# Probabilities times values in two blocks per group, and shift rows placed by DMA

**Profiler page.** The page is one execution under the profiler, slowest core; times in us unless marked ns, Lnnn a source line. Parts: engine busy times, 40 slices in busy tenths (PEclk is TensorE's granted clock), DMA queues, the critical chain, the costliest instruction groups (busy, mean ns, idle before and its releaser), DMA issues.

```text
span 667.2 us, 12435 instructions
## 1 busy us (share of the span) xinstructions
PE 617.0 (92%) x3688; PEld 383.9 (58%) x3688; DVE 472.8 (71%) x949; ACT 361.6 (54%) x641; POOL 306.2 (46%) x446
## 2 busy tenths in 40 slices
PE   3588999999999999999999998689999799999993
PEld 3354555656655655565656655356776466666662
DVE  3776767877867867877867878945778855665664
ACT  2056766756656656656656656434455344444441
POOL 5624343633633643643642633524554344554553
PEclk9999999999989989999999999689999999999998
DMA  8311211221121121221121140000110101101001
GB/s 271 86 33 25 48 25 38 36 57 38 32 56 37 34 55 33 38 55 36 34 55 38 33 119 1 0 32 0 33 59 21 48 1 47 49 0 47 16 0 32
DMA packets 20718, 28.35 MB, mean 42 GB/s; under 512 B 4273, under 2 KB 9041, under 8 KB 20561
## 3 DMA queue, kind: packets, MB, share of 16 engines
q1 hardware_dynamic: 20688, 28.00, 17.3%
HBM read 9.11 MB, written 6.29 MB: 23 GB/s over the span
## 4 chain that ended last, share of the span: by engine, by line
PE 71%; DVE 12%; POOL 6%; issue 5%; ACT 4%; DMA 1%; SPq 0%; POOLq 0%; ACTq 0%; DVEq 0%
PE ps_b L470 12%; PE ps_o L486 11%; PE ps_a L437 10%; PE ps_a L397 4%; PE ps_a L399 4%; PE ps_a L398 4%; PE ps_a L440 4%; DVE negmax L933 4%; PE ps_o L397 4%; PE ps_b L615 3%; PE ps_m L496 2%; DVE after L900 2%; PE ps_o L399 2%; PE ps_o L398 2%; POOL rstd L1250 2%
## 5 line engine op out<-in xcount | busy, mean ns | idle before, releaser
L747 ACT ACTIVATE pt<-ps_b 128x512 f32<-128x512 f32 (+1 forms) x352 | 191.7, 558 | 127.9 <-PE ps_b L470 124.1
L933 DVE TENSOR_REDUCE negmax<-ps_a 128x2 f32<-128x1024 f32 (+2 forms) x192 | 196.8, 1040 | 43.6 <-PE ps_a L440 41.5
L470 PE MATMUL ps_b<-qd,km 104*128 104x256 f32 (+3 forms) x512 | 168.3, 388 | 5.5 <-ACT pt L747 4.3
L1367 POOL TENSOR_TENSOR km<-pt,km 128x512 fp32r<-128x512 f32 x72 | 93.2, 1294 | 110.9 <-ACT km L837 109.9
L470 PEld LDWEIGHTS ps_b<-qd,km 104*128 104x128 f32 x512 | 85.1, 195 | 74.7 <-ACT pt L747 37.4
L437 PE MATMUL ps_a<-km,qd 96*128 96x512 f32 (+1 forms) x352 | 115.1, 402 | 9.8 <-DMA km<-qk_split 6.6
L1273 POOL TENSOR_SCALAR_AFFINE_SELECT pt<-pt 64x512 f32<-64x512 f32 x128 | 88.9, 694 | 75.9 <-ACT pt L747 56.1
L486 PE MATMUL ps_o<-pt,vaug 128*32 128x512 f32 (+3 forms) x1024 | 99.1, 462 | 2.3 <-POOL pt L1278 2.3
L830 ACT ACTIVATE pt<-ps_a,b13c 128x512 f32<-128x512 f32 x72 | 49.5, 689 | 81.4 <-PE ps_a L399 80.6
L1167 DVE SCALAR_TENSOR_TENSOR pt<-ps_a,b13c,pt 128x512 f32<-128x512 f32 x64 | 48.0, 750 | 53.3 <-PE ps_b L615 45.1
L437 PEld LDWEIGHTS ps_a<-km,qd 96*128 96x128 f32 x352 | 63.4, 199 | 14.9 <-issue 6.7
(11 more groups left out here) (148 smaller groups left out, 868.2 us busy)
## 6 DMA issues: line engine op xcount, KB each, us to landing
qd<-qk_split SPq DMA_DIRECT2D x32, 128.0 KB
km<-qk_split SPq DMA_DIRECT2D x128, 32.0 KB
qd<-qk_split SPq DMA_DIRECT2D x32, 64.0 KB
km<-qk_split SPq DMA_DIRECT2D x128, 16.0 KB
xfT_kept<-xfs_hi SPq DMA_DIRECT2D x8, 256.0 KB, 2.1
xfT_kept<-xfs_lo SPq DMA_DIRECT2D x8, 256.0 KB, 2.2
xfT_hi<-xfT_kept SPq DMA_DIRECT2D x8, 256.0 KB, 3.1
xfT_lo<-xfT_kept SPq DMA_DIRECT2D x8, 256.0 KB, 3.4
```

Of the source, the lines that this page charges most:

```text
L470: last = nc.tensor.matmul(bank[:, i * width:i * width + width], km[0:ROWS_SHIFTED, g, j, P * k:P * k + P], qd[0:ROWS_SHIFTED, g, 0:width], ...
L747: nc.scalar.activation(pt[:, k, heads[0]:heads[0] + len(heads), T - width:T], src, ACT.Exp).then_inc(exps_done, 1)
L933: nc.vector.tensor_reduce(negmax[:, g % 2, t, heads[0]:heads[0] + len(heads)], src, AX.X, ALU.max, negate=True).then_inc(maxes_done, 1)
L1367: nc.gpsimd.tensor_tensor(h_lo[p % 3], hbuf[p % 3], h_hi[p % 3].bitcast(F32), ALU.subtract).then_inc(h_split, 1)
```

**Old kernel.**

| | before |
|---|---|
| time, median of 3 (range) | 671.97 us (670.59 to 672.33) |
| span of the profiled execution | 667.2 us |
| TensorE busy | 617.0 us, 92% |
| VectorE, ScalarE, GpSimd busy | 71%, 54%, 46% |
| share of TensorE in the chain that ended last | 71% |
| first transposed scores start at | 36.90 us |
| TensorE waiting in 70 to 450 us, largest sum, for ScalarE at L470 | 4.3 us, 10 times |

**Computes.**

```python
q, k, v = (heads(x @ W.T + b) for W, b in ...)        # 16 heads of 8 channels
scores = jnp.einsum('bqhd,bkhd->bhqk', q, k) * attn_scale[0]
scores = jnp.where(mask[None, None], -jnp.inf, scores) # chunks of 64: a query sees keys of its own chunk up to itself, and of later chunks
attn = jax.nn.softmax(scores, axis=-1)
out = jnp.einsum('bhqk,bkhd->bqhd', attn, v).reshape(B, T, C)
return out @ Wo.T + bo
```

**Change tried.** The values of the group before go in two blocks, tiles 3 and 2 together behind the first transposed unit, tiles 1 and 0 together behind the sixth. The shift of the next group, 128 x 32, is transposed by one instruction into the last 128 columns of the bank that unit 7 uses (that unit is 384 columns wide). ScalarE copies these 32 rows to `shift_T` in SBUF ahead of unit 7's exponentials, and SyncE's queue places them in four DMAs, one for each tile of 128 tokens. The banks of the transposed scores alternate by group and unit, as no unit is left out for the shift any more.

```diff
--- before.py
+++ after.py
@@ -60,12 +60,13 @@
 EXP_UNITS = [(3, (0,)), (3, (1,)), (3, (2,)), (3, (3,)), (2, (0,)), (2, (1,)), (2, (2,)), (2, (3,)),
              (1, (0, 1)), (1, (2, 3)), (0, (0, 1, 2, 3))]
 NV = len(EXP_UNITS)
-SHIFT_PLACE = 8
-
-
-def exp_bank(v):
-
-    return v % 2 if v < SHIFT_PLACE else (v + 1) % 2
+SHIFT_UNIT = 7
+SHIFT_DMAS = NT
+
+
+def exp_bank(g, v):
+
+    return (g + v) % 2
 
 
 
@@ -183,6 +184,7 @@
         vraw = sb("vraw", [P, NT, C])
         negmax = sb("negmax", [P, 2, NT, HG])
         shift = sb("shift", [P, NT, 2 * HG])
+        shift_T = sb("shift_T", [NT * 2 * HG, P])
         o_raw = sb("o_raw", [P, G, T])
         rsum = sb("rsum", [P, NT, H])
         oT_hi = sb("oT_hi", [P, T], F32R)
@@ -244,6 +246,7 @@
         scores_ready, maxes_done = sem("scores_ready"), sem("maxes_done")
         shift_hi, shift_split = sem("shift_hi"), sem("shift_split")
         shift_in_psum, shift_placed = sem("shift_in_psum"), sem("shift_placed")
+        shift_evacuated = sem("shift_evacuated")
         st_ready, exps_done, masks_done = sem("st_ready"), sem("exps_done"), sem("masks_done")
         pv_done, o_evacuated = sem("pv_done"), sem("o_evacuated")
         misc_ready, misc_evacuated = sem("misc_ready"), sem("misc_evacuated")
@@ -336,8 +339,16 @@
                     sp.dma_start(km[2 * rows_of + D * j:2 * rows_of + D * (j + 1), g, j, :].bitcast(F32),
                                  qk_split[own, 1, 1, :].bitcast(F32)).then_inc(kq_in[g], 16)
 
+            def place_shift(b, g):
+
+                sp.wait_ge(shift_evacuated, b * G + (g + 1))
+                for t in range(NT):
+                    sp.dma_start(qd[ROWS:ROWS_SHIFTED, g, P * t:P * t + P].bitcast(F32),
+                                 shift_T[2 * HG * t:2 * HG * (t + 1), :]).then_inc(shift_placed, 16)
+
             for g in range(G):
                 place_group(0, g)
+            place_shift(0, 0)
 
             def save_xf(b, number):
 
@@ -357,14 +368,18 @@
                 sp.dma_start(out_dram[:, batch_of(b, NT), :], out_sb).then_inc(stored, 16)
 
             for g in range(G):
+                place_shift(*follower(0, g, True))
                 place_group(1, g)
             with sp.Fori(1, B - 1) as b:
                 for g in range(G):
+                    place_shift(*follower(b, g, True))
                     place_group(b + 1, g)
                 save_xf(b - 1, use_number(b, "xfT"))
             sp.wait_ge(xf_saved, 32 * (B - 2) + 1)
             load_xf(0, 0)
             load_xf(1, 1)
+            for g in range(G - 1):
+                place_shift(*follower(LAST, g, False))
             save_xf(B - 2, use_number(LAST, "xfT"))
             load_xf(2, 0)
             save_xf(LAST, use_number(B, "xfT"))
@@ -442,30 +457,25 @@
                                             start=False, stop=True)
                 last.then_inc(scores_ready, 1)
 
-            def shift_rows(b, g):
-
-                n = b * G + g
-                pe.wait_ge(shift_split, n + 1)
-                if not (isinstance(n, int) and n == 0):
-
-                    pe.wait_ge(exps_done, n * NV + (SHIFT_PLACE - 1 - NV))
-                for t in range(NT):
-                    last = nc.tensor.transpose(ps_b[0][0:2 * HG, P * t:P * t + P], shift[:, t, :], ident)
-                last.then_inc(shift_in_psum, 1)
-
-            def scores_T(b, g, v):
+            def shift_rows(b, g, bank):
+
+                pe.wait_ge(shift_split, b * G + (g + 1))
+                nc.tensor.transpose(ps_b[bank][0:NT * 2 * HG, T - P:T],
+                                    shift[:, :, :].rearrange("p t i -> p (t i)"), ident).then_inc(shift_in_psum, 1)
+
+            def scores_T(b, g, v, shift_of=None):
 
                 k, heads = EXP_UNITS[v]
                 n = b * G + g
                 if v == 0:
-                    pe.wait_ge(shift_placed, n + 1)
-                if v == SHIFT_PLACE + 1 and not (isinstance(n, int) and n == B * G - 1):
-                    pe.wait_ge(shift_placed, n + 2)
-                elif not (isinstance(n, int) and n == 0 and v < 2):
-
-                    pe.wait_ge(exps_done, n * NV + (v if v == SHIFT_PLACE else v - 1))
+                    pe.wait_ge(shift_placed, n * (16 * SHIFT_DMAS) + 16 * SHIFT_DMAS)
+                if not (isinstance(n, int) and n == 0 and v < 2):
+
+                    pe.wait_ge(exps_done, n * NV + (v - 1))
+                if shift_of:
+                    shift_rows(*shift_of, exp_bank(g, v))
                 width = P * (k + 1)
-                bank = ps_b[exp_bank(v)]
+                bank = ps_b[exp_bank(g, v)]
                 for i, j in enumerate(heads):
                     last = nc.tensor.matmul(bank[:, i * width:i * width + width],
                                             km[0:ROWS_SHIFTED, g, j, P * k:P * k + P],
@@ -520,9 +530,10 @@
                             scores(*ahead[m])
 
                     scores_ahead(0)
+                    scores_T(b, g, 0)
                     if has_before:
                         values(*before, 3)
-                    scores_T(b, g, 0)
+                        values(*before, 2)
                     if g == 0 and stage:
                         pe.wait_ge(xn_ready, b + 2)
                         transpose_tiles(use("xT"), xn)
@@ -535,26 +546,21 @@
                     if g == 1 and stage:
                         project_T(use("q"), 0)
                     scores_T(b, g, 2)
-                    if has_before:
-                        values(*before, 2)
                     scores_T(b, g, 3)
                     scores_ahead(2)
                     if g == 1 and tail:
                         o_transposes(b - 1, 3, use("otr3"))
                     scores_T(b, g, 4)
+                    scores_T(b, g, 5)
                     if has_before:
                         values(*before, 1)
-                    scores_T(b, g, 5)
+                        values(*before, 0)
                     scores_ahead(3)
                     if g == 1 and stage:
                         project_T(use("k"), 1)
                     scores_T(b, g, 6)
                     scores_ahead(4)
-                    scores_T(b, g, 7)
-                    if has_before:
-                        values(*before, 0)
-                    if follower(b, g, stage):
-                        shift_rows(*follower(b, g, stage))
+                    scores_T(b, g, SHIFT_UNIT, follower(b, g, stage))
                     if g == 3 and tail:
                         pe.wait_ge(xf_ready, b)
                         transpose_tiles(use("xfT"), xf)
@@ -588,7 +594,7 @@
                 scores(0, 0, u)
             for u in range(NU // 2):
                 scores(0, 1, u)
-            shift_rows(0, 0)
+            shift_rows(0, 0, 1)
             iteration(0, tail=False, stage=True)
             with pe.Fori(1, B - 1) as b:
                 iteration(b, tail=True, stage=True)
@@ -729,11 +735,14 @@
                 nc.scalar.activation(vraw[:, :, :].rearrange("p t c -> p (t c)"), bank_of(number), ACT.Identity
                                      ).then_inc(misc_evacuated, 1)
 
-            def place_shift(b, g):
-
-                act.wait_ge(shift_in_psum, b * G + (g + 1))
-                nc.scalar.activation(qd[ROWS:ROWS_SHIFTED, g, :], ps_b[0][0:2 * HG, :], ACT.Identity
-                                     ).then_inc(shift_placed, 1)
+            def evacuate_shift(b, g, bank):
+
+                n = b * G + g
+                if not (isinstance(n, int) and n == 0):
+                    act.wait_ge(shift_placed, n * (16 * SHIFT_DMAS))
+                act.wait_ge(shift_in_psum, n + 1)
+                nc.scalar.activation(shift_T[:, :], ps_b[bank][0:NT * 2 * HG, T - P:T], ACT.Identity
+                                     ).then_inc(shift_evacuated, 1)
 
             def exponentials(b, g, v):
                 k, heads = EXP_UNITS[v]
@@ -743,7 +752,7 @@
                     act.wait_ge(pv_done, n * NT - k)
                 act.wait_ge(st_ready, n * NV + (v + 1))
                 width = P * (k + 1)
-                src = ps_b[exp_bank(v)][:, 0:len(heads) * width].rearrange("p (h q) -> p h q", q=width)
+                src = ps_b[exp_bank(g, v)][:, 0:len(heads) * width].rearrange("p (h q) -> p h q", q=width)
                 nc.scalar.activation(pt[:, k, heads[0]:heads[0] + len(heads), T - width:T], src, ACT.Exp
                                      ).then_inc(exps_done, 1)
 
@@ -773,15 +782,16 @@
                 for g in range(G):
                     before = (b, g - 1) if g else (b - 1, G - 1)
                     for v in range(NV):
+                        if v == SHIFT_UNIT and follower(b, g, stage):
+                            act.wait_ge(st_ready, (b * G + g) * NV + (v + 1))
+                            evacuate_shift(*follower(b, g, stage), exp_bank(g, v))
                         exponentials(b, g, v)
-                        if v == SHIFT_PLACE - 1 and g == 1 and not tail:
```

(7 more changed lines are left out.)

**After the run.** Slower: a run takes 18.0% more time than it did.

The kernel after takes 791.43 us (median of 4 runs, 788.30 to 795.09) against 671.34 us before (median of 4 runs, 670.59 to 672.33): a ratio of 1.180, 95% interval 1.175 to 1.184. The profiled execution spans 788.4 us, 121.2 us more than before. TensorE is busy for 644.4 us, 82% of the span.

What follows compares the result with a forecast made beforehand. The prediction took TensorE to bound the attention stage; 101 us of cost less 20 us of gain, and less some overlap, gave 748 us, 8 times in 10 between 715 and 780, slower 0.94.

Steps and rivals of the forecast that it cites:

- The main cause of the loss: Second group of a batch: shift behind ten issues taking 7.0 us; about 7.5 us of wait in seven batches, 52 us.
- the 11 us at the start: Kernel start: SyncE's queue busy until 43.2, so first scores at about 48 instead of 36.9, costing 11 us.
- the gain: Attention stage: two blocks fewer and one transpose for four save TensorE some 0.7 us per group, about 20 us over 32.
- One term: Ordinary groups: shift path of 5.6 us against about 4 available, so 1.6 us of wait in 24 groups, 38 us.
- overlap: Whole kernel: some unspecified amount taken off the sum of 101 less 20 us.
- 101: Whole kernel: the waits for the shift rows, 38, 52 and 11 us, summed to 101 us.
- The strongest other side: SyncE's queue: small transfers pass in 0.1 us, the ten ahead drain as fast; only gain left, about 655 us; faster 0.04.

**Why the prediction was wrong in size.**

I forecast 748 us, 715 to 780, and slower; it is slower, at 791.4 us against 671.3 us before, but above that range.

**The main cause of the loss** was in the prediction: the shift rows now go through SyncE's queue, which works in order, and in the second group of each batch they stand behind ten issues of the next batch's operands that take 7.0 us. TensorE then idles for 7.8 to 8.5 us, seven times, 58.9 us of the 75.0 us that it waits for the shift rows in all. The shift path alone, with the values still in four blocks, took 750.3 us, 79.7 us more than before, with 61.5 us of such waits. In the kernel after, with the same transfers in another order on the queue, the long wait fell from 8.5 to 1.3 us and the kernel took 764.8 us; with the shift on GpSimd's queue, no wait for it was longer than 3.6 us and the kernel took 762.4 us. The forecast, 7.5 us seven times, came from the issue times in the rows, and so did the 11 us at the start (10.5 measured). The Trainium skill, DMA: Bandwidth & Descriptors, section "Issuing engines are not separate DMA queues", calls the time of a sequencer to start a DMA usually small relative to the DMA; here it was not, with 0.62 us per issue of 4 KB beside 1.70 us from issue to landing, and fourteen issues in a row.

**The step that failed is the gain.** I held that TensorE bounds the stage, so that what the change takes from it counts in full: two blocks of values fewer at 0.3 to 0.5 us per group, and one transpose instead of four at 0.3 us, 20 us in all. For the shift path it held: with that path alone TensorE's work at full clock fell by 13.1 us, and of the three kinds of group without a long wait two took 0.4 and 0.8 us less than before (the third, held up by 0.65 us of wait for ScalarE's copy of the outputs, 0.4 us more). The two blocks did the opposite. Alone they made the kernel 2.4% slower, 687.9 us, and put on top of the shift path alone they cost 41.1 us.

I had read a duration of a block as fixed cost plus columns, and the price was nearly right: 0.27 us per group was saved inside the blocks. What was wrong is that nothing else would need that time. The four blocks lay between the units of transposed scores, and TensorE worked on them while ScalarE's exponentials freed a PSUM bank for the next unit; put together, they leave TensorE waiting for ScalarE. With the two blocks alone the exponentials take 23.4 us of the chain of waits in the attention stage, against 6.7 us before, and of the 488 matmuls of transposed scores 100 start within 0.06 us of the end of the exponential that frees their bank, against 35 (32 with the shift path alone, 79 with both parts). By the usual distance between the same two matmuls, these starts are some 20 us later in sum than before, an estimate from the starts in the two traces; less the 8 us saved inside the blocks, that is some 12 of the 15.5 us lost. The profile lists only part of it as waits of TensorE, which rose in all from 9.8 to 21.5 us, and counts the rest as work, 369.3 us at full clock against 366.9 us. This is read from the traces; no run changed the exponentials or their banks. The Trainium skill, TensorEngine Tiling (Array Packing), section "Key Properties", says that a change of tiling mode drains TensorE, by which fewer blocks should have paid; this case shows 0.27 us per group saved inside the blocks and none in the sum.

**The two parts together cost more than their sum.** The shift path alone cost 79.7 us, the two blocks alone 15.5 us, both 120 us. With four blocks, the one of tile 3 stands ahead of the first transposed scores and works while the shift travels, and the long wait is 7.3 us; with two, nothing does, and it is 8.5 us. Putting the four blocks back into the kernel after took 41.1 us off: by the trace, in slices of 1 us, 13.5 us less wait for the shift, 16.9 us less of other idle time, 6.9 us less at half clock, 2.5 us less work. The prediction kept the two parts apart and let the blocks move behind the wait at no price.

**The clock was left out.** The granted clock falls to half, 1.2 GHz, in an idle stretch of 8.5 us and stays there for the next 5.3 us of work. In all, half clock cost 37.3 us after and 3.4 us before, by busy time and granted clock in slices of 1 us. With unused matmuls in the long waits, the clock behind them stayed full and the kernel took 777.4 us, 14 us less. That part of the 34 us is shown. The rest is not explained by the long waits: with the shift on GpSimd, where no wait for it was longer than 3.6 us, half clock still cost 41.2 us, and what brings it on there was not isolated. The Trainium skill, TensorE: Matmul & The Clock Gate, section "What's actually happening", has an idle TensorE fall to 1.2 GHz and a busy one back to 2.4; the trace agrees, at granted clocks of 0.50 and 1.00.

**One term was far too large.** I expected 1.6 us of wait in each of 24 ordinary groups, 38 us; 5.6 us were measured, in five places. I had let the landing begin at the end of the fourth issue; it takes its 1.70 us from the beginning of that issue. From the transposed shift to the scores' start it is then 0.94 us to the first issue, 2.0 us to the fourth, 1.7 us of landing and 0.1 us more, 4.8 us, and TensorE's other work of the group, with its waits for ScalarE and VectorE, filled about as much. So errors pulled against each other: 32 us too much here, and the other way about 34 us of clock, 22 us of other waits, 9 us of gain, 7 us of the long waits and 5 us that I had taken off for overlap. That the shift path alone came out at 750.3 us, so near to the 748 us forecast for the whole change, is luck: it waited 61.5 us for the shift rows where I had 101, and half clock cost it 27 us more than before.

**The strongest other side** that I named, small transfers issued in 0.1 us and the queue drained as fast, is ruled out by the trace: 624 ns was the shortest issue of the shift, and those of operands kept their 0.6 to 0.75 us.

What stays open: that the two blocks lose by the waits for ScalarE's exponentials is read from the traces, and no run isolated these from the waits for VectorE and for ScalarE's copies (0.6 to 1.3 us at several places in a batch). No run here had the shift path without any queue ahead of it and with the values in four blocks, so whether the one transpose would pay then was not tried.

**What to carry to other kernels.**

Before a DMA is put between two steps of a tight chain, list what stands ahead of it in its queue at that moment, by issue times and not by bytes: ten issues of 0.7 us cost more here than the data. Changing the order within that queue moves the wait to the next user of it; it goes only as far as the queue has room. Small blocks of work between dependent steps can be cover for the latency of other engines, so a saving in their own duration counts only after asking what will wait in their place.

**What was not expected of the hardware.**

An issue of a 4 KB DMA of eight rows holds SyncE's queue for 0.62 us, as long as one of 128 KB (0.62 us), while one of 256 KB between SBUF and DRAM held it for 0.35 us. Issued from GpSimd, four of them hold that engine for 2.12 us. Merging two pairs of matmul blocks of 32 columns of weights saved only 0.27 us of their 2.70 us per group (1.64 and 0.79 us instead of four), and a profile that shows TensorE busy can hide the cost: most of the waiting that the merged blocks laid bare stands in it as busy time.
